# A Mamba block with a ternary feed-forward on eight cores: the gate by one Silu per tile, its 1/std in PSUM, and ternary weights from two comparisons

**Profile.** The page is one execution under the profiler, slowest core; times in us unless marked ns, Lnnn a source line. Parts: engine busy times, 40 slices in busy tenths (PEclk is TensorE's granted clock), DMA queues, the critical chain, the costliest instruction groups (busy, mean ns, idle before and its releaser), DMA issues. The chain is left out here.

```text
span 133.7 us, 1546 instructions; the slowest of 8 cores (129.3 to 133.7 us)
## 1 busy us (share of the span) xinstructions
PE 105.9 (79%) x414; PEld 73.7 (55%) x414; DVE 114.8 (86%) x286; ACT 84.8 (63%) x196; POOL 79.7 (60%) x43
## 2 busy tenths in 40 slices
PE   6809989998484946999856399998669899499970
PEld 6304443596243835868644277685458578268420
DVE  2040799999999999988999996899999999999992
ACT  3021499984999059999979971592997797400120
POOL 0000000995767799999559969735999965642320
PEclk9996899999997797699999856999999999959999
DMA  4999400049999940000000000000000000000004
GB/s 140 173 255 276 170 0 0 10 102 124 217 392 303 224 139 0 0 0 5 0 0 2 0 0 0 0 0 0 0 2 0 5 2 0 0 0 0 0 0 157
DMA packets 3946, 9.02 MB, mean 67 GB/s; under 512 B 305, under 2 KB 1233, under 8 KB 3938
## 3 DMA queue, kind: packets, MB, share of 16 engines
q1 hardware_dynamic: 3938, 8.93, 25.6%
HBM read 8.37 MB, written 0.56 MB: 67 GB/s over the span
## 5 line engine op out<-in xcount | busy, mean ns | idle before, releaser
L592 PE MATMUL early_drive<-diag_b,duT 128*128 128x256 f32 x128 | 37.6, 423 | 14.0 <-DVE early_decay L769 12.3
L323 POOL TENSOR_TENSOR drive<-du,b_rows 128x1024 f32<-128x1024 f32 x16 | 38.5, 2413 | 9.1 <-DVE du L752 4.8
L592 PEld LDWEIGHTS early_drive<-diag_b,duT 128*128 128x128 f32 x128 | 25.1, 208 | 22.9 <-DVE early_decay L769 9.7
L336 POOL TENSOR_TENSOR weighted<-weighted,c_rows 128x1024 f32<-128x1024 f32 x12 | 29.2, 2434 | 11.3 <-DVE weighted L790 11.1
L439 ACT ACTIVATE decay<-own_delta,a_neg 128x256 f32<-128x256 f32 x64 | 29.5, 463 | 6.8 <-DVE weighted L803 4.4
L425 ACT ACTIVATE early_decay<-reach,a_neg 128x256 f32<-128x256 f32 x64 | 31.5, 495 | 0.0
L612 PE MATMUL y_sum<-weighted,small 128*128 128x256 f32 x112 | 31.4, 409 | 0.0
L790 DVE TENSOR_TENSOR_SCAN weighted<-decay,drive 128x512 f32<-128x512 f32 x24 | 29.2, 1216 | 0.0
L769 DVE SCALAR_TENSOR_TENSOR early_decay<-early_decay,early_drive 128x256 f32<-128x256 f32 x64 | 25.6, 412 | 3.0 <-PE early_drive L592 2.4
L612 PEld LDWEIGHTS y_sum<-weighted,small 128*128 128x128 f32 x112 | 23.1, 209 | 6.2 <-issue 2.8
L349 POOL TENSOR_SCALAR neg_mean_w<-ones,row_sum 128x128 f32<-128x128 f32 x4 | 2.8, 714 | 22.7 <-DVE abs_w L887 22.7
(11 more groups left out here) (114 smaller groups left out, 152.8 us busy)
## 6 DMA issues: line engine op xcount, KB each, us to landing
b_rows<-bc_scratch SPq DMA_DIRECT2D x4, 512.0 KB, 11.7
c_rows<-bc_scratch SPq DMA_DIRECT2D x4, 512.0 KB, 12.3
w_ff<-in_w_ffn SPq DMA_DIRECT2D x1, 1024.0 KB, 10.0
gate<-in_rows SPq DMA_DIRECT2D x1, 1024.0 KB, 12.6
w_and_ctx<-in_w_and_ctx SPq DMA_DIRECT2D x2, 320.0 KB, 3.4
x1T<-in_xT SPq DMA_DIRECT2D x1, 512.0 KB, 16.6
out<-x1b SPq DMA_DIRECT2D x2, 256.0 KB, 2.0
w_and_ctx<-in_w_and_ctx SPq DMA_DIRECT2D x1, 384.0 KB, 8.0
```

What stands on the lines that cost most here:

```text
L323: pool.tensor_tensor(drive[:, group % DRIVE_RING], du[:, et % 2, BEFORE:].unsqueeze(1).broadcast_to([P, GN, OWN]), b_rows[:, g * GN:(g + 1 ...
L336: pool.tensor_tensor(slot, slot, c_rows[:, g * GN:(g + 1) * GN, :], ALU.mult).then_inc(s_pool_weighted, 1)
L592: last = pe.matmul(early_drive[:, pair % 2, c * PN * P:(c + 1) * PN * P], duT[:, et % 2, c, :], diag_b[:, g, c, j:j + PN, :].rearrange("p ...
```

**Starting point.**

| | before |
|---|---|
| median of 2 runs | 136.55 us (135.45 to 137.65) |
| profiled execution | 135.71 us, span of its slowest core 133.7 us |
| spans of the cores | 129.3 to 133.7 us |
| VectorE (DVE) busy | 114.8 us, 86% |
| TensorE (PE) busy | 105.9 us, 79% |
| ScalarE (ACT) busy | 84.8 us, 63% |
| GpSimd (POOL) busy | 79.7 us, 60% |

**Reference program.**

```python
# hidden = ctx_1024 [4,512,256];  z = layernorm(x) over the last axis
x_in  = einsum('ed,bld->bel', in_proj_w, hidden)
u     = silu(causal_conv4(x_in) + conv_b)
dt_lo, Bm, Cm = split(einsum('ke,bel->bkl', x_proj_w, u))
delta = softplus(dt_proj_w @ dt_lo + dt_proj_b);  A = -exp(A_log)
state = state * exp(delta*A) + (delta*u)*Bm        # for each of 16 states, along L
y     = (sum over states of state*Cm  +  D*u) * silu(z)
x     = x + y^T
# ternary feed-forward
threshold = 0.7 * mean(|w|, axis=-1)
q   = 1 where w > threshold, -1 where w < -threshold, else 0
out = x + layernorm(x) @ q.T + bias
```

**Change tried.**

- The gate silu(z): before, three stages on ScalarE (Exp of each tile, one Ln, one Exp) gave the sigmoid without a change of function table, VectorE multiplied it by z less its mean, and y was scaled by 1/std when it was taken. Now ScalarE loads the table of Silu at step 20, does one Silu for each of 4 tiles with scale and bias, and loads the table of Exp and Ln again; y is a plain product.
- 1/std of the gate: the Newton step works in four columns of the PSUM bank `start`.
- Ternary weights: before, ScalarE made |w| and sign(w), VectorE one comparison times sign; GpSimd spread the row means and TensorE turned weights and subtracted means by pairs of matmuls, two and a half quarters of it ahead of the loop. Now VectorE makes two comparisons from w, ScalarE subtracts the mean in the loop (steps 3 to 6), and TensorE turns by transposes at pairs 3 to 6, through one bank, each copied out by ScalarE at steps 9, 11, 13 and 15.
- exp(A_log) is made at the start of the kernel, between two table loads; the gate's moments of all tiles and diag_d are made after softplus of tile 0, just ahead of the loop.

```diff
--- before.py
+++ after.py
@@ -67,11 +67,10 @@
 ACT_SLOT = {"exponent": 6, "logarithm": 7, "own_delta": 11, "copy_duT": 14}
 DVE_SLOT = {"round_off": 7, "log_max": 7, "delta": 8, "du": 9, "reach": 9, "take_y": 14}
 
-ACT_FIRST = {"own_delta": 1, "seed": 2, "ternary": {7: 2, 10: 3}}
-SIGMOID_AT = (19, 21, 26)
-GATE_AT = (28, 45, 47, 61)
+ACT_FIRST = {"own_delta": 1, "seed": 2, "center": (3, 4, 5, 6), "ternary": (9, 11, 13, 15)}
+GATE_AT = 20
 DVE_FIRST = {"diagonal": 1, "gate": 3}
-PE_FIRST = {"ternary": {2: (2, (2, 3)), 5: (3, (0, 1, 2, 3))}}
+PE_FIRST = {"ternary": (3, 4, 5, 6)}
 PE_SLOT = {"project_dt": 2, "turn_du": 7}
 FEED_AT = (29, 33)
 
@@ -123,14 +122,15 @@
         ones = sb("ones", [P, BEFORE])
         diag_d = sb("diag_d", [P, ET, P])
         ternary = sb("ternary", [P, ET, DI])
+        centered = sb("centered", [P, ET, DI])
         w_ff = sb("w_ff", [P, ET, DI])
-        abs_w = sb("abs_w", [P, ET, DI])
-        sign_w = sb("sign_w", [P, ET, DI])
+        below = sb("below", [P, ET, DI])
         abs_sum = sb("abs_sum", [P, ET])
         threshold = sb("threshold", [P, ET])
+        neg_threshold = sb("neg_threshold", [P, ET])
         ff_bias = sb("ff_bias", [P, DI])
         row_sum = sb("row_sum", [P, ET])
-        neg_mean_w = sb("neg_mean_w", [P, ET, P])
+        neg_mean_w = sb("neg_mean_w", [P, ET])
 
 
         conv = sb("conv", [P, ET, L])
@@ -158,7 +158,6 @@
 
         gate = sb("gate", [P, ET, L])
         gate_stats = sb("gate_stats", [P, ET, 6])
-        sigma = sb("sigma", [P, ET, OWN])
         x1T = sb("x1T", [P, ET, OWN])
         y = sb("y", [P, ET, OWN])
         x1b = sb("x1b", [P, TT, DI])
@@ -169,7 +168,6 @@
         half_var = [sb(f"half_var{i}", [P, ET]) for i in range(2)]
         r_tmp = [sb(f"r_tmp{i}", [P, ET]) for i in range(2)]
         rstd = [sb(f"rstd{i}", [P, ET]) for i in range(2)]
-        neg_rstd = sb("neg_rstd", [P, ET])
         shift = sb("shift", [P, ET])
 
 
@@ -180,7 +178,7 @@
         proj = ps("proj", [P, BANK])
         in_banks = [decay[:, 0, :], decay[:, 1, :], decay[:, 2, :], early_drive[:, 0, :]]
         first_duT = decay[:, DECAY_RING - 1, 0:BEFORE]
-        ternary_banks = [start[:], decay[:, 0, :]] + [y_sum[:]] * 2
+        r_work = start[:, STEPS:STEPS + ET]
         fed_banks = [proj[:], early_drive[:, 0, :]]
         x1_banks = [early_drive[:, 1, :], start[:]]
 
@@ -203,10 +201,11 @@
         s_a_exp = sem("s_a_exp")
         s_a_neg = sem("s_a_neg")
         s_abs_w = sem("s_abs_w")
-        s_sign_w = sem("s_sign_w")
         s_threshold = sem("s_threshold")
         s_ternary = sem("s_ternary")
+        s_below = sem("s_below")
         s_neg_mean = sem("s_neg_mean")
+        s_centered = sem("s_centered")
         s_ternary_turned = sem("s_ternary_turned")
         s_ternary_copied = sem("s_ternary_copied")
         s_in_proj = [sem(f"s_in_proj{e}") for e in range(ET)]
@@ -242,7 +241,6 @@
         s_dve_weighted = sem("s_dve_weighted")
         s_pool_weighted = sem("s_pool_weighted")
         s_summed = sem("s_summed")
-        s_sigma = sem("s_sigma")
         s_gate = sem("s_gate")
         s_late = sem("s_late")
         s_y = sem("s_y")
@@ -344,10 +342,6 @@
                 pool.tensor_tensor(x1T[:, et, :], x1T[:, et, :], y[:, et, :], ALU.add).then_inc(s_x1T, 1)
 
 
-            for e in range(ET):
-                pool.wait_ge(s_ternary, e + 1)
-                pool.tensor_scalar(neg_mean_w[:, e, :], ones[:, 0:P], row_sum[:, e:e + 1], -1.0 / DI, ALU.mult,
-                                   ALU.mult).then_inc(s_neg_mean, 1)
             pool.wait_ge(s_b_copied, 1)
             pool.wait_ge(s_mask, 1)
             for g in range(NG - 1):
@@ -451,30 +445,31 @@
             def absolute(e):
                 if e == 0:
                     act.wait_ge(ld_ff, 16)
-                act.activation(abs_w[:, e, :], w_ff[:, e, :], ACT.Abs,
+                act.activation(below[:, e, :], w_ff[:, e, :], ACT.Abs,
                                accum_out=abs_sum[:, e:e + 1]).then_inc(s_abs_w, 1)
 
-            def sign(e):
-                act.activation(sign_w[:, e, :], w_ff[:, e, :], ACT.Sign).then_inc(s_sign_w, 1)
+            def center(e):
+
+                act.wait_ge(s_neg_mean, 1)
+                act.activation(centered[:, e, :], centered[:, e, :], ACT.Identity,
+                               bias=neg_mean_w[:, e:e + 1]).then_inc(s_centered, 1)
 
             def copy_ternary(k):
                 act.wait_ge(s_ternary_turned, k + 1)
-                act.activation(ternary[:, k, :], ternary_banks[k], ACT.Copy).then_inc(s_ternary_copied, 1)
-
-            def sigmoid(stage):
-
-                if stage == 0:
-                    act.wait_ge(s_newton[0], NEWTON + 2)
-                    for e in range(ET):
-                        act.activation(sigma[:, e, :], gate[:, e, BEFORE:], ACT.Exp, bias=shift[:, e:e + 1],
-                                       scale=neg_rstd[:, e:e + 1]).then_inc(s_sigma, 1)
-                else:
-                    act.wait_ge(s_sigma, ET + stage - 1)
-                    if stage == 1:
-                        act.activation(sigma[:], sigma[:], ACT.Ln, bias=1.0).then_inc(s_sigma, 1)
-                    else:
-                        act.activation(sigma[:], sigma[:], ACT.Exp, scale=-1.0).then_inc(s_sigma, 1)
-
+                act.activation(ternary[:, k, :], y_sum[:], ACT.Copy).then_inc(s_ternary_copied, 1)
+
+            def make_gates():
+
+                act.wait_ge(s_newton[0], NEWTON + 3)
+                act.preload_act_table_set("silu_and_others")
+                for e in range(ET):
+                    act.activation(gate[:, e, BEFORE:], gate[:, e, BEFORE:], ACT.Silu, bias=shift[:, e:e + 1],
+                                   scale=rstd[0][:, e:e + 1]).then_inc(s_gate, 1)
+                act.preload_act_table_set("natural_log_exp_and_others")
+
+            act.preload_act_table_set("natural_log_exp_and_others")
+            act.wait_ge(ld_small, 16)
+            act.activation(a_neg[:], a_log, ACT.Exp).then_inc(s_a_exp, 1)
             act.preload_act_table_set("silu_and_others")
             for e in range(ET - 1):
                 tap(e)
@@ -483,26 +478,19 @@
             silu_u(0)
             for e in range(1, ET):
                 absolute(e)
-            silu_u(1)
-            silu_u(2)
-            sign(0)
-            silu_u(3)
             for e in range(1, ET):
-                sign(e)
+                silu_u(e)
             act.wait_ge(s_x_proj, 1)
             act.wait_ge(s_fill, 3)
             act.activation(x_dbl[0:2 * DS + DR, :], proj[0:2 * DS + DR, :], ACT.Copy).then_inc(s_x_dbl, 1)
             act.preload_act_table_set("natural_log_exp_and_others")
             act.wait_ge(s_b_turned, 1)
             act.activation(b_turned[:].rearrange("p c n -> p (c n)"), start[:, 0:CH * DS], ACT.Copy).then_inc(s_b_copied, 1)
-            act.activation(a_neg[:], a_log, ACT.Exp).then_inc(s_a_exp, 1)
             absolute_x(0)
             for piece in range(len(pieces(0))):
                 exponent(0, piece)
                 logarithm(0, piece)
 
-            for k in range(2):
-                copy_ternary(k)
             copy_duT(0)
             act.wait_ge(s_a_neg, 1)
 
@@ -527,11 +515,12 @@
                         copy_own_delta(0)
                     if n == ACT_FIRST["seed"]:
                         seed_rstd(0, ET)
+                    if n in ACT_FIRST["center"]:
+                        center(ACT_FIRST["center"].index(n))
                     if n in ACT_FIRST["ternary"]:
-                        copy_ternary(ACT_FIRST["ternary"][n])
-                for stage, at in enumerate(SIGMOID_AT):
-                    if k == at:
-                        sigmoid(stage)
+                        copy_ternary(ACT_FIRST["ternary"].index(n))
+                if k == GATE_AT:
+                    make_gates()
 
             for t in reversed(range(TT)):
                 act.wait_ge(s_x1_turned, TT)
@@ -613,20 +602,15 @@
                                      start=False, stop=((p == NP - 1 or pair == PE_PAIRS - 1) and i == PN - 1))
                 last.then_inc(s_summed, 1)
 
-            def turn_ternary(k, blocks):
-
-                if k == ET - 1:
+            def turn_ternary(k):
+
+                if k == 0:
+                    pe.wait_ge(s_centered, ET)
+                else:
                     pe.wait_ge(s_ternary_copied, k)
-                for e in blocks:
-                    turned = ternary_banks[k][:, e * P:(e + 1) * P]
-                    if k == 0:
-                        pe.wait_ge(s_ternary, e + 1)
-                    pe.matmul(turned, abs_w[:, e, k * P:(k + 1) * P], ident, start=True, stop=False)
-                    if k == 0:
-                        pe.wait_ge(s_neg_mean, e + 1)
-                    last = pe.matmul(turned, neg_mean_w[:, e, :], ident, start=False, stop=True)
-                if blocks[-1] == ET - 1:
-                    last.then_inc(s_ternary_turned, 1)
```

(69 more changed lines are left out.)

**Forecast.** VectorE was taken to bound the loop, with TensorE at 79% next. The terms -6.7 + 4 - 1.5 + 1 sum to -3.2 us, so 133.4 us, range 130.0 to 137.5 us.

**Effect.** New time over old: 1.0186, so slower.

| | before | changed |
|---|---|---|
| median | 136.61 us (10 runs, 134.97 to 138.49) | 139.40 us (11 runs, 137.87 to 141.79) |
| ratio | | 1.0186, 95% interval 1.0129 to 1.0243 |

The kernel became 1.9% slower, where 2.3% faster had been forecast (133.4 us, range 130.0 to 137.5).

The account below looks back on a forecast made before the run.

Parts of the forecast that it names:

- What VectorE loses in the loop (-6.7 us): In the loop, VectorE sheds four gate products, 4.7 us, and most of a 2.36 us product of 4 columns: -6.7 us.
- The waits for ScalarE (+1 us): In the loop, ScalarE's added centering and step-20 block of near 4.5 us cost 1 us of waits in all.
- the ring of three decay pairs: At step 20, three decay pairs should nearly hide ScalarE's block of near 4.5 us, leaving +1 us of waits in all.
- The regain at the loop's start (-1.5 us): At the loop's start, TensorE and ScalarE get ahead, 3 us of waits shrink, and about 1.5 us comes back.
- Ahead of the loop (+4 us): Ahead of the loop, mainly four comparisons (+1.6 us) and holds by GpSimd (+3 us) start the loop some 4 us later.
- The prediction's own way to the other side: Comparisons, row means, diag_d held 2 us each, loop 8 us late, scans starved 2 us: about 139.5 us.
- A rival that fell in the main: TensorE's low clock from 28 to 50 us slows tile 0; keeping it full takes 1.5 to 4 us off.

**Why the prediction was wrong.**

The prediction added four terms: 6.7 us won by VectorE in the loop, 4 us lost ahead of it, 1.5 us regained at the loop's start, and 1 us of waits for ScalarE; in sum 3.2 us faster. Measured: 2.5 us slower (1.86% of 136.6 us). The first term came true. The other three were each wrong in the same direction: the loss ahead of the loop was sized too small, the regain did not come, and the waits in tile 0 were put far too low.

**The main cause is the ternary work as it is now made, with the order ahead of the loop that came with it.** With it alone, the gate left as before, the kernel took 143.35 us against 136.55 us, ratio 1.0498; with the gate alone it took 133.94 us, ratio 0.9812. The gate's part helps, but by about half of what was forecast for it. Of what was taken out by itself, the ternary work inside the loop weighs most: with centering, turns and copies left out of the changed kernel the ratio was 0.9898 instead of 1.0186. With diag_d (the four small products that put D on a diagonal) moved back out of GpSimd's busy stretch it was 1.0122. The two table loads of the gate, left out by themselves, gave 0.9975.

- **What VectorE loses in the loop (-6.7 us): right.** The four gate products had taken 4.7 us, and tiles 1 to 3 became 5.0 us shorter (57.9 to 52.9 us) in every kernel with the new gate and in none without it. One instruction of 4 columns in the Newton step or right behind it had taken 2.2 to 2.36 us on every core before (on six cores the product, on two a later one); with the gate alone the start of the loop became 1.9 us shorter. One hold stayed: the first instruction of the Newton step, also of 4 columns, still goes from SBUF to SBUF, and took 1.59 us on core 1, ending with a GpSimd drive to within 0.03 us.

- **The waits for ScalarE (+1 us): this step failed.** In the loop VectorE waits 4.2 to 5.7 us for ScalarE in the changed kernel and waited 0.2 to 1.2 us before. ScalarE's block at step 20 is 4.7 us: 1.28 us of table load, 2.08 us of four Silus, 1.28 us of table load. It was to be nearly hidden by the ring of three decay pairs. It is not. VectorE waits 2.9 and 0.8 us for the next early decays in the changed kernel, and still 2.2 and 0.8 us on core 1 with the gate alone, where ScalarE has fewer copies of weights to make, and earlier ones. There, on core 1, the block began at 54.59 us and VectorE ran out of work at 57.59 us: a lead of 3.0 us where 5.2 us of block and of the decays behind it had to be hidden. Without the two table loads the 2.9 us vanish and the kernel gains 2.1%. With the ternary work left out of the loop the waits for ScalarE are 0.8 to 3.3 us, so its copies take part of ScalarE's lead too. In the whole change tile 0 grew by 5.2 us (19.4 to 24.5 us by rounded medians). With the gate alone it grew by 3.5 us, and 0.4 to 2.1 us of that, on seven cores, is another thing: a softplus instruction of VectorE, from SBUF to SBUF, took 1.03 to 2.79 us instead of 0.67 us.

- **The regain at the loop's start (-1.5 us): did not come, and its source had been misplaced.** It was to come out of 3 us of waits at the loop's start. In the kernel before VectorE had no such wait before its first scan on any core. The 3.0 us of the slowest core (core 4, first scan at 41.5 us) stand later:

```profile
57.41 0.42 DVE L769 SCALAR_TENSOR_TENSOR early_decay<-early_decay,early_drive 128x256 f32<-128x256 f32 x1 [0.55 <-PE early_drive L592]
...
63.39 0.42 DVE L769 SCALAR_TENSOR_TENSOR early_decay<-early_decay,early_drive 128x256 f32<-128x256 f32 x1 [0.58 <-ACT early_decay L425]
...
81.39 0.42 DVE L769 SCALAR_TENSOR_TENSOR early_decay<-early_decay,early_drive 128x256 f32<-128x256 f32 x1 [1.45 <-PE early_drive L592]
...
86.93 0.42 DVE L769 SCALAR_TENSOR_TENSOR early_decay<-early_decay,early_drive 128x256 f32<-128x256 f32 x1 [0.40 <-PE early_drive L592]
```

The stretch from the loop's start to the first scan is 0.8 us shorter in the whole change than with the gate alone, and that is a hold that had been taken earlier, ahead of the loop: the product diag_b took 1.25 us instead of 2.07 us on the cores where diag_d was held. In tile 0 new waits came instead. The four turns of the weights go through one bank, so TensorE waits for ScalarE's copy (1.09, 1.19 and 0.55 us on core 1), and VectorE waits 0.2 to 2.6 us for TensorE's early drives. With centering, turns and copies left out of the loop, tile 0 was 2.5 us shorter, though VectorE still waited up to 2.1 us for TensorE.

- **Ahead of the loop (+4 us): right in kind, the holds sized too small.** For instructions held by GpSimd 3 us were set down; on core 1 they cost 5.6 us, 4.06 us at diag_d and 1.57 us at the row means. The stretch from the end of the convolution to the loop grew from 12.9 to 19.5 us. On core 1 there are 1.67 us for the four new comparisons (0.42 us each, as estimated), 1.74 us for the negative row means (0.17 us where nothing holds them), and 4.93 us instead of 0.87 us for diag_d, which now meets GpSimd's drives; less 0.79 us for the sign of A, that makes 6.7 us. With diag_d put back before the comparisons, every core showed 15.4 to 15.5 us, but the kernel gained only 0.64%, within the overlap of the intervals. Of the 4.1 us, 1.3 us only moved on: diag_b, the next product from SBUF to SBUF, took 2.56 us on seven cores, where it had taken 1.25 us on the five cores that held diag_d longest. So 2.5 us of the stage are there on all cores. That the comparisons and the means make them is read from the rows; no run took them out. On three cores of the changed kernel the means were not held, and VectorE waited 1.3 to 1.4 us for ScalarE's softplus input instead, so freeing the means alone would have won little there.

The prediction's own way to the other side, held instructions everywhere and a starved scan, had given about 139.5 us, near the 139.4 us measured. Its parts were others: the four comparisons were not held, the loop started 6.6 us later and not 8 us, and the waits for ScalarE were 4.2 to 5.7 us and not 2 us.

VectorE's long durations agree with a rule of the Trainium skill, page "SBUF — State Buffer", section "Who interferes with whom": VectorE and GpSimd share a pair of SBUF ports, and an instruction that needs the pair is kept out for the whole length of one that holds it. The trace agrees: diag_d took 4.93 us on one core and 0.84 us on another, where it fell between two drives.

The page "ScalarE: Activation LUTs" of the Trainium skill, section "What ACT_TABLE_LOAD costs", gives about 1283 ns for a load, and the trace has 1.28 us. It gives a drain of 1380 ns beside it; that isn't to be seen here, since the load began at 62.64 us, right behind the activation before it, and the first Silu followed at 63.93 us. For this kernel the measured 1.28 us counts.

**A rival that fell in the main.** TensorE's granted clock was at its lower level of 1.2 GHz for most of 28 to 50 us (0.50 to 0.70 of full on core 1), after it had sat idle before the loop. With matmuls of ones in those gaps it was at 2.4 GHz from 28 to 42 us on core 1 and to 50 us on core 2; the kernel took as long as without them (ratio 1.0195 against 1.0186), and VectorE's waits for ScalarE stayed 4.2 to 4.4 us. So the low clock up to there is not the cause. Behind 50 us it was not tested: four transposes took 1.11 us at the lower level and 0.66 us at the higher.

**Open.** The two parts of the change give 0.9812 and 1.0498 alone, 1.030 as a product, and 1.0186 together. In VectorE's stages they simply add up: from the end of the convolution to its last instruction the gate alone is 2.6 us shorter than before, the ternary work with its order 6.7 us longer, and both together 4.0 us longer. The stages are medians over cores and the kernel's time is that of the slowest, so why the times do not add up in the same way is open. How the 2.9% that the loop's ternary work costs divides between VectorE's waits and the chance of which cores are held ahead of the loop is open too.

**What to carry to other kernels.**

A block on a helper engine is hidden only by the lead that the engine really has at that step (3.0 us here, for a block of 4.7 us), and that is read from the trace as the time between the block's start and the moment at which the bottleneck would run dry; the depth of the ring does not say it. Waits that a change is to win back have to be looked up by their time in the trace, not only by their sum. Work of VectorE from SBUF to SBUF, even of 4 columns, belongs where GpSimd is idle; moved into GpSimd's busy stretch it can cost the rest of a GpSimd instruction each time, and when it is moved out again the next such instruction may be held in its place. And four turns through one PSUM bank, copied out by an engine that has other work between, tie two engines together: such work belongs into idle time, or perhaps into several banks, which was not tried here.

**What the runs showed of the hardware.**

- Four products of 128 columns on VectorE took 0.84 or 4.93 us, the same instructions on two cores in one execution, by whether GpSimd's drives ran beside them.
- A small size did not spare an instruction the hold, nor did a strided operand: one of 4 columns, which reads every second element, took 1.59 us beside a GpSimd drive. In the kernel before it took 1.59 or 1.60 us on five cores, and on core 4 0.20 us, where it began at 37.77 us, between two drives (the next began at 38.02 us).
- A table load took 1.28 us, with 0.01 us of gap ahead of it (the activation before it ended at 62.63 us) and behind it.
- With the four small products moved away from GpSimd's drives, the next product from SBUF to SBUF (128x1024) took 2.56 us instead of 1.25 us: a hold can move to the next instruction.
